# Flamingo block (cross-attention and a mixture of experts): the six loads of expert weights issued from SyncE's queue instead of ScalarE's

## The diff under test

The function `load_experts` moves, unchanged but for the engine, from ScalarE's program to SyncE's. It is no longer called in ScalarE's step 1, but by SyncE right behind the loads of token chunk 1, for which SyncE doesn't wait. The semaphores, their counts, the data and the destination tiles stay as they are.

```diff
@@ block.sync
             sp.dma_start(wu_sb[:, :, :], wuT.rearrange("(c p) n -> p c n", p=P)).then_inc(wu_in, 16)
 
+            def load_experts():
+                sp.dma_start(wg_raw[:, :], wg).then_inc(ffw_in, 16)
+                sp.dma_start(w1_raw[:, 0:E, :], w1.rearrange("e h f -> h e f")).then_inc(ffw_in, 16)
+                sp.dma_start(w1_raw[:, E, :], ws1).then_inc(ffw_in, 16)
+                sp.dma_start(w2_sb[:, 0:E, :, :].rearrange("p e c n -> p (e c) n"),
+                             w2.rearrange("e f h -> (e f) h").rearrange("(k p) n -> p k n", p=P)).then_inc(w2_in, 16)
+                sp.dma_start(w2_sb[:, E, :, :], ws2.rearrange("(c p) n -> p c n", p=P)).then_inc(w2_in, 16)
+                sp.dma_start(bs1_sb[:, :], bs1).then_inc(w2_in, 16)
+
             for c in range(1, TILES // CK):
                 if c >= 2:
                     sp.wait_ge(xlo_ready, CK * (c - 1))
                 load_tokens(c)
+                if c == 1:
+                    load_experts()
@@ block.scalar
-            def load_experts():
-                sc.dma_start(wg_raw[:, :], wg).then_inc(ffw_in, 16)
...
-                sc.dma_start(bs1_sb[:, :], bs1).then_inc(w2_in, 16)
-
@@
             def step(s):
-                if s == 1:
-                    load_experts()
                 transposed(0, 0, s)
```

## What the kernel has to compute

```python
def _L0_xattn_ref(emb, context, Wq, Wk, Wv, Wu, bu, qn_w, qn_b, kn_w, kn_b):   # 16 heads of 64
    q, k, v = heads(emb @ Wq.T), heads(context @ Wk.T), heads(context @ Wv.T)
    q = _layernorm(q, qn_w, qn_b)
    k = _layernorm(k, kn_w, kn_b)
    attn = softmax(einsum('bhqd,bhkd->bhqk', q, k) / sqrt(64))
    out = einsum('bhqk,bhkd->bhqd', attn, v)
    return merge(out) @ Wu.T + bu

def _moe_forward(x, Wg, W1, b1, W2, b2, Ws1, bs1, Ws2, bs2):    # 8 experts, 512 hidden units, top 2
    probs = softmax(x @ Wg)
    vals, idx = top_k(probs, 2)
    cw = scatter(idx, vals / (sum(vals) + 1e-9))
    y = einsum('tef,efh->teh', silu(einsum('th,ehf->tef', x, W1) + b1), W2) + b2
    out = einsum('te,teh->th', cw, y)
    return out + 0.1 * (silu(x @ Ws1 + bs1) @ Ws2 + bs2)

x = x + tanh(g_xattn) * _L0_xattn_ref(_layernorm(x), ctx, ...)
x = x + tanh(g_ffn) * _moe_forward(_layernorm(x), ...)
```

## Baseline

| what | value |
|---|---|
| median of 3 runs | 760.97 us (759.17 to 762.27) |
| the profiled execution's own time | 757.15 us |
| span in the profile | 755.1 us |
| mean granted TensorE clock | 0.906 of full speed |
| TensorE matmul (PE) busy | 612.6 us (81%) |
| TensorE weight load (PEld) busy | 531.3 us (70%) |
| VectorE (DVE) busy | 480.6 us (64%) |
| ScalarE (ACT) busy | 456.8 us (60%) |
| GpSimd (POOL) busy | 363.6 us (48%) |
| chain that ended last, largest shares | PE 56%, ACT 11%, DVE 11%, issue 8%, DMA 3%, ACTq 3% |

### One profiled run, no edit

The page is one execution under the profiler, slowest core; times in us unless marked ns, Lnnn a source line. Parts: engine busy times, 40 slices in busy tenths (PEclk is TensorE's granted clock), DMA queues, the critical chain, the costliest instruction groups (busy, mean ns, idle before and its releaser), DMA issues.

```text
span 755.1 us, 21530 instructions
## 1 busy us (share of the span) xinstructions
PE 612.6 (81%) x7702; PEld 531.3 (70%) x7702; DVE 480.6 (64%) x1191; ACT 456.8 (60%) x967; POOL 363.6 (48%) x713
## 2 busy tenths in 40 slices
PE   3709999999999999999998588777734989898950
PEld 1508787877878778787787476766634989898940
DVE  5626888888888888888887356645552444444417
ACT  4517888888888888888887235333402545454515
POOL 3423556555555555555654315554461545454540
PEclk9869999999999999999999668887865999999985
DMA  7180000000100000000000040111033212222218
GB/s 245 41 263 18 2 30 3 3 30 2 31 2 3 30 3 30 2 3 3 2 2 3 1 79 32 40 35 35 29 79 63 76 59 76 67 72 71 72 42 327
DMA packets 30038, 37.90 MB, mean 50 GB/s; under 512 B 4993, under 2 KB 20625, under 8 KB 29809
## 3 DMA queue, kind: packets, MB, share of 16 engines
q1 hardware_dynamic: 20800, 21.42, 9.5%
q0 software_dynamic: 4720, 9.89, 4.0%
q10 hardware_dynamic: 4416, 5.25, 2.6%
HBM read 23.13 MB, written 13.42 MB: 48 GB/s over the span
## 4 chain that ended last, share of the span: by engine, by line
PE 56%; ACT 11%; DVE 11%; issue 8%; another core or an unknown queue 5%; DMA 3%; ACTq 3%; POOL 2%; SPq 0%; DVEq 0%; POOLq 0%
PE ps L1039 8%; PE ps L1221 8%; PE ps L1012 6%; PE ps L1014 5%; PE ps L1013 5%; PE ps L1065 4%; PE ps L1048 4%; ACT prob L419 4%; PE ps L1080 4%; PE ps L1207 3%; PE ps L1209 3%; ACT qk_T L404 3%; PE ps L1208 2%; ACTq L348 2%
## 5 line engine op out<-in xcount | busy, mean ns | idle before, releaser
L663 POOL DMA_INDIRECT results<-spo,xs_ix x78 | 75.2, 964 | 87.2 <-DVE spo L986 72.2
L740 DVE TENSOR_REDUCE ss<-wide 128x16 f32<-128x1024 f32 x64 | 78.1, 1220 | 53.0 <-ACT wide L380 45.9
L509 ACT ACTIVATE qk_T<-ps,b_cols 128x256 f32<-128x256 f32 x156 | 61.9, 474 | 75.9 <-PE ps L1209 69.9
L404 ACT ACTIVATE qk_T<-ps,lnw 128x512 f32<-128x512 f32 x128 | 96.7, 787 | 15.4 <-issue 14.1
L1039 PE MATMUL ps<-ident,wide 128*128 128x128 f32 x512 | 76.3, 282 | 32.3 <-ACT qk_T L404 31.5
L1039 PEld LDWEIGHTS ps<-ident,wide 128*128 128x128 f32 x512 | 57.9, 142 | 58.8 <-ACT qk_T L404 44.5
L1012 PE MATMUL ps<-w_hi,xc_hi 128*128 128x512 f32 x192 | 91.7, 477 | 7.3 <-DVE w_lo L683 3.8
L646 POOL DMA_INDIRECT routed<-w_raw,slot x64 | 62.2, 972 | 70.9 <-issue 53.3
L747 DVE TENSOR_TENSOR wide<-ps,rstd 128x512 f32<-128x512 f32 x128 | 81.7, 680 | 3.7 <-POOL rstd L598 3.3
L380 ACT ACTIVATE wide<-ps 128x512 f32<-128x512 f32 x128 | 77.3, 606 | 5.0 <-PE ps L1014 5.0
L1014 PE MATMUL ps<-w_hi,xc_lo 128*128 128x512 f32 x192 | 77.2, 402 | 0.0
(11 more groups left out here) (175 smaller groups left out, 1419.7 us busy)
## 6 DMA issues: line engine op xcount, KB each, us to landing
v_sb<-routed SPq DMA_DIRECT2D x39, 129.0 KB
xc_in<-in_x SPq DMA_DIRECT2D x8, 256.0 KB, 2.9
xc_in<-in_ctx SPq DMA_DIRECT2D x8, 256.0 KB, 3.2
w_raw<-in_L_ffn_W ACTq DMA_DIRECT2D x1, 2048.0 KB, 9.7
wide<-results SPq DMA_DIRECT2D x4, 512.0 KB, 4.9
w_raw<-results SPq DMA_DIRECT2D x4, 512.0 KB, 8.0
out_x<-x_res SPq DMA_DIRECT2D x8, 256.0 KB, 3.9
x_res<-in_x SPq DMA_DIRECT2D x1, 1792.0 KB, 8.5
```

The source lines that it names most:

```text
L404: nc.scalar.activation(qk_T[:, n, 4 * j:4 * j + 4, :].rearrange("p a n -> p (a n)"), ps[6 + j][:, :], ACT.Identity, bias=lnw[:, 2 * n + 1: ...
L663: gp_.indirect_dma_start(out=results[:, :], out_offset=bass.IndirectOffsetOnAxis(ap=xs_ix[:, b4, a:a + 1], axis=0), in_=yb[:, b4, a, :], i ...
L740: nc.vector.tensor_reduce(ss[:, n, :], sq[:, n, :].rearrange("p (h d) -> p h d", h=HEADS), AX.X, ALU.add).then_inc(ss_ready[n], 1)
```

## Timing with the edit

New time over old: 0.975, so faster.

The changed kernel took 743.81 us (median of 4 runs, 740.97 to 745.08) against 761.43 us before (median of 4, 759.17 to 762.27): the ratio is 0.975, with a 95% interval of 0.9712 to 0.9787. That is 17.6 us less between the medians. The profiled execution took 740.97 us, with a span of 738.9 us against 755.1.

A forecast was written before the change was run, and what follows sets the result against it. The prediction took the attention pipeline to be held by ScalarE's own sequencer, at an issue among the six expert loads. Sum: 760.97 - 15.9 + 0.5 = about 745.5 us, range 742 to 750 us.

The forecast's parts named there:

- the block lay on the path in full: Attention pipeline, 40 to 55 us: the other engines stop with ScalarE, so its whole stall, about 15.9 us, counts.
- the stall is an issue waiting for room behind the transfers ahead of it: ScalarE's expert loads: one issue, 12.17 us, was read as waiting for queue room while the transfers ahead drain.
- SyncE could carry the hold: SyncE has nothing to issue from 16.0 to 39.3 us, so about 16 us of issuing fits there.
- The size of the block: ScalarE's stall in the attention pipeline: steps of 28.61 and 12.70 us differ by about 15.9 us, which should go.
- The gain of up to 1 us from the restored clock: TensorE's clock fell to 0.59 in the pause; a step at the restored clock may win up to 1 us.
- What is given back: Expert loads at about 16 to 35 us, over computing, may hold instruction fetches or early tiles: 0 to 3 us.
- The rival, that the burst beside computing starves the other engines,: Pipeline fills 16 us or more later, time about 763 us; chances given: within 0.5% 0.03, slower 0.02.

## Afterwards

### Why the prediction was right, and where a term was off

**The main cause.** Before the change, ScalarE issued the six loads of expert weights itself, between its activations. The issue of the small load Ws2 (256 KB, the shared expert's second layer), right behind the 2 MB load W2 (the eight experts' second layer) in the same queue, held ScalarE for 12.17 us. With the issues around it ScalarE's next activation was late by 15 us, and TensorE ran no matmul from 40 to 55 us. With the loads on SyncE the same point of the pipeline, the first split of tokens behind the hold, is reached 16.6 us earlier (50.10 against 66.69 us), and the kernel took 743.81 us instead of 761.43 us. SyncE is held instead, for 10.67 us, at a time when it has nothing else to do.

**That the block lay on the path in full** was right, as the 16.6 us show.

**That the stall is an issue waiting for room behind the transfers ahead of it** was a reading of one row, and the runs bear it out. With only the order changed, all six loads still on ScalarE and W2 last, ScalarE went on at 45.03 us instead of 55.46 us, and the kernel took 0.9877 of the time before. The hold depends on what is queued: 12.17 us with 2.3 MB of first-layer weights issued just ahead of W2, 8.08 us with 0.5 MB of tokens ahead of it, and 6.43 and 5.84 us with nothing else issued just ahead of it in that queue. It is thus no fixed cost of issuing. It also ended shortly before W2 had landed: at 54.45 us before the change, with W2 landing at 57.8 us (41.38 + 16.4), and at 31.33 us after it, with W2 landing at 34.7 us (19.81 + 14.9). Not every issue behind a large load is held: W2 itself, behind those 2.3 MB, took 0.86 us. What exactly the issue waits for, a number of pieces or of bytes, no run shows. That only its own queue counts is shown for small loads alone: with W2 issued by SyncE at 39.40 us, ScalarE issued a 256 KB load at 39.78 us and a 2 KB load at 40.22 us in 0.41 and 0.53 us, while SyncE's own next load, at 40.25 us, was held for 5.84 us.

The Trainium skill, page "DMA: Bandwidth & Descriptors", section "Issuing engines are not separate DMA queues", says that the loads of all engines run on the same 16 DMA engines, and that spreading them saves only the time that a sequencer takes to initiate them, "which is usually small relative to the DMA itself". The first half agrees: the traces before and after both show the burst at about full DMA share, whichever engine issued it. The second doesn't fit here: the issue of Ws2 took 12.17 us of the 16.2 us from its start to the landing of its data, and the measurement decides.

**That SyncE could carry the hold** was right. It was free from 32.51 us, and its next loads, at 39.58 us, wait for GpSimd's split in any case.

**The size of the block, put at 15.9 us, was the term that was off**: it was 16.8 us in the traces that were compared. The prediction took it as the step with the hold, 28.61 us, less the step behind it, 12.70 us, as a normal one. That later step has a pause of TensorE in it, which the timeline of TensorE in the kernel before puts down to "issue":

```profile
74.02 0.98 PE L1080 MATMUL ps<-spo,v_sb 64*64 64x64 f32 x50
75.63 0.45 PE L1080 MATMUL ps<-spo,v_sb 64*64 64x64 f32 x14 [0.63 <-issue]
```

All 26 steps behind it that the trace has took 11.76 or 11.77 us, and the step in which the hold stood before takes 11.79 us after. So the block is 28.61 - 11.79 = 16.8 us. Of these, 15.1 us are ScalarE's two idle stretches in it (0.97 and 14.11 us); most of the rest goes with the restart at half clock (0.51 granted from 55 to 60 us). The same step, with a dip of the clock and without a hold on ScalarE, took 13.1 us in two other traces, one of them a second trace of the changed kernel on another chip; against that trace the block is 28.61 - 13.10 = 15.5 us. So 15.9 us lies inside what the runs show, but it was found with a step that wasn't a normal one. The pause isn't left over from the hold either, as the same step took 12.68 us in the changed kernel and 12.68 to 13.31 us in all eight traces.

**The gain of up to 1 us from the restored clock** was counted twice, since the step with the hold already holds the slow restart, and the difference of the two steps takes it in.

**What is given back, put at 0 to 3 us for the burst beside computing**, was next to nothing: where two kernels were granted like clocks, the one with the burst reached the split of tokens behind it 0.05 us later than one without it, and one with the first-layer half of the burst reached it at the same time as the kernel before. The traces also hold costs that the prediction didn't name. In the changed kernel one later step took 13.07 us, with a pause of TensorE of 1.08 us inside it. Four of the six further traces have a pause there too, one of them with all six loads on ScalarE, so it isn't tied to the change, and its cause stays open. By the router's first matmul the gain had shrunk from 16.6 to 14.3 us; the stages behind it took 316.1 instead of 318.0 us, which makes 16.2 us between the spans. Those stages took 308.0 to 320.9 us over eight traces on three chips, in kernels that are alike there, and 318.5 us in the second trace of the changed kernel. So the 1.9 us gained there, and the 1.4 us by which the medians differ more than the spans, can't be given a cause from these runs. That the sum came within 2 us of 743.81 us is in part luck: it had the block too small by 0.9 us, left out 2.3 us that were lost again behind the first split, and left out 1.9 us that the later stages gave and 1.4 us between medians and spans. A second measurement of the changed kernel, on another chip, gave 13.3 us instead of 17.6.

**The rival, that the burst beside computing starves the other engines,** failed: with the second-layer loads issued by SyncE at about 40 us, over a full pipeline, TensorE was busy for all of the 4 us from 44 to 48 us, at 99% DMA share; and in the changed kernel itself the pipeline was late by 0.23 us behind the burst, not by 16 us.

### What to carry to other kernels

Look for long rows of an issuing queue on an engine that also computes: what counts is not only how large a load is, but which issue stands behind it in the same queue, and how much is queued there. Move such loads to an engine that has nothing to issue for that long; where none is free, issue the large load last. Here the order alone won 10 of the 16.6 us at the first split of tokens behind the hold, and 8.8 us between the medians on a chip on which the move to SyncE won 13.3 us. And take the length of a normal step from several steps: here the one next to the disturbance carried a pause of its own in every kernel.

### What the runs showed that I had not expected

- The row that is long is that of a 256 KB load, 12.17 us, while W2's own issue, 2 MB, took 0.86 us: the cost of a large load is shown on its successor.
- The same step of the pipeline, at the same work, took 11.8 or 13.1 us. In the two traces with 13.1 us the granted clock of TensorE was 0.64 and 0.75 in the window from 40 to 44 us, where the two with 11.8 us had 1.00, although TensorE was busy for 2.8 and 2.3 of the 4 us; one trace of each pair had the DMA burst there, the other hadn't.
- Over eight traces the router's and the experts' stages took 308.0 to 320.9 us with the same work, and that spread is more than half of what the change brought. The four shortest are the four of one chip, on which the kernel before is 10 us faster too (751.76 against 761.43 us).
